# Attention plus gated feed-forward on eight cores: the product with V of two blocks issued together behind every second block's scores

**Trace summary.** How to read it: one execution, slowest core, us unless ns; L and a number is a source line. 1 busy time by engine, 2 the same in 40 slices (tenths; PEclk the granted TensorE clock), 3 DMA queues, 4 the chain that set the end, 5 groups by cost and what they waited for, 6 DMA issues and landing times.

```text
span 1803.6 us, 45174 instructions; the slowest of 8 cores (1792.6 to 1803.6 us)
## 1 busy us (share of the span) xinstructions
PE 1657.6 (92%) x15795; PEld 755.5 (42%) x15795; DVE 1105.4 (61%) x2211; ACT 1206.4 (67%) x1479; POOL 86.1 (5%) x136
## 2 busy tenths in 40 slices
PE   7999999999898989999999999999998998799775
PEld 3444444433444333333434354443344434343444
DVE  1333437956586558766585655894678565866455
ACT  1455677888687867866465548788777886785353
POOL 2000000010000010001000000000100000000001
PEclk8999999999999999999999999999999999999998
DMA  9821236564523590224122215332432334232543
GB/s 159 180 30 40 68 61 139 148 137 114 161 72 84 107 204 19 77 66 141 37 66 64 83 39 163 89 94 84 139 97 75 97 97 140 60 99 64 165 131 129
DMA packets 92840, 181.19 MB, mean 100 GB/s; under 512 B 9680, under 2 KB 17872, under 8 KB 92624
## 3 DMA queue, kind: packets, MB, share of 16 engines
q1 hardware_dynamic: 66960, 121.67, 23.0%
q0 software_dynamic: 25664, 56.63, 15.5%
HBM read 169.88 MB, written 31.46 MB: 112 GB/s over the span
## 4 chain that ended last, share of the span: by engine, by line
PE 66%; DVE 14%; issue 8%; DMA 6%; ACT 5%; DVEq 1%; POOL 0%; ACTq 0%; POOLq 0%
PE psg L559 39%; PE pspv L559 11%; PE psa L559 7%; PE psb L559 5%; PE psds L559 5%; DMA outT<-y 3%; ACT pb L699 2%; DVE aba L831 2%; DMA y<-xT 2%; DVE sa L871 2%; DMA xtb<-xT 2%; DVE sb L889 2%; DVE sf L921 1%; DVE xra L899 1%; DVE lnm L852 1%
## 5 line engine op out<-in xcount | busy, mean ns | idle before, releaser
L699 ACT ACTIVATE pb<-psa 128x1024 bf16<-128x1024 f32 x512 | 522.2, 1020 | 393.6 <-PE psa L559 389.3
L699 ACT ACTIVATE pb<-psb 128x1024 bf16<-128x1024 f32 x512 | 521.6, 1019 | 0.0
L559 PE MATMUL psg<-xtb,wr 128*128 128x512 bf16 (+1 forms) x1472 | 352.7, 377 | 18.6 <-DMA xtb<-xT 7.3
L559 PE MATMUL pspv<-pb,vtb 128*32 128x512 bf16 x4096 | 316.3, 386 | 15.7 <-DVE ta L819 14.3
L831 DVE TENSOR_TENSOR aba<-ta,rc 32x256 bf16<-32x256 f32 x512 | 213.0, 416 | 22.0 <-ACT rc L709 14.2
L559 PE MATMUL psb<-qtb,ktb 64*128 64x512 bf16 x1024 | 197.5, 379 | 27.6 <-ACT pb L699 23.5
L559 PE MATMUL psa<-qtb,ktb 64*128 64x512 bf16 x1024 | 200.7, 388 | 11.2 <-ACT pb L699 11.1
L559 PEld LDWEIGHTS psg<-xtb,wr 128*128 128x128 bf16 x1472 | 129.9, 99 | 180.8 <-issue 70.7
L559 PE MATMUL psds<-pb,one 128*32 128x256 bf16 x4096 | 201.7, 274 | 0.0
L559 PE MATMUL psg<-xra,wr 128*128 128x512 bf16 (+1 forms) x704 | 156.3, 360 | 13.6 <-ACT sg L725 12.2
L559 PEld LDWEIGHTS psds<-pb,one 128*32 128x32 bf16 x4096 | 110.4, 97 | 111.7 <-issue 1.2
(11 more groups left out here) (53 smaller groups left out, 1403.3 us busy)
## 6 DMA issues: line engine op xcount, KB each, us to landing
wr<-wsc SPq DMA_DIRECT2D x408, 256.0 KB, 2.7
y<-xT POOLq DMA_DIRECT2D x32, 512.0 KB, 7.5
wr<-wts POOLq DMA_DIRECT2D x56, 256.0 KB, 6.5
wsc<-wr SPq DMA_DIRECT2D x56, 256.0 KB, 3.4
outT<-y POOLq DMA_DIRECT2D x28, 512.0 KB, 6.8
xtb<-xT POOLq DMA_DIRECT2D x8, 1024.0 KB, 22.5
outT<-y POOLq DMA_DIRECT2D x8, 256.0 KB, 2.9
musb<-mus SPq DMA_DIRECT2D x1, 9.0 KB, 1.8
```

Source lines behind the costliest of these rows:

```text
L559: return pe.matmul(out, lhsT, rhs, start=start, stop=stop, tile_position=tp, skip_group_check=True)
L699: act.activation(PB[:, pb + 1024 * e:pb + 1024 * (e + 1)], SQ[e][:, :], AF.Exp, scale=SCALE).then_inc(exp_done, 1)
```

**Starting point.**

| what | value |
|---|---|
| time, median of 3 runs | 1817.55 us (1803.07 to 1821.99) |
| the profiled execution: its own time | 1805.12 us |
| its span, slowest core | 1803.6 us (cores: 1792.6 to 1803.6) |
| TensorE (PE) busy | 1657.6 us, 92% |
| ScalarE (ACT) busy | 1206.4 us, 67% |
| VectorE (DVE) busy | 1105.4 us, 61% |
| chain that ended last, by engine | PE 66%, DVE 14%, issue 8%, DMA 6%, ACT 5% |

**Task.**

```python
def attn(x, kernel, WO):                       # x: 16 x 2048 x 1024, 16 heads of 64
    q = einsum('bsm,hmd->bhsd', x, kernel[0]); k = ...kernel[1]; v = ...kernel[2]
    scores = einsum('bhsd,bhtd->bhst', q, k) / (64 * 64 * 16)
    out = einsum('bhst,bhtd->bhsd', softmax(scores), v)
    return einsum('bsf,fm->bsm', out.transpose(0, 2, 3, 1).reshape(b, s, 1024), WO[0])

def ffn(x, W_r, W_k, W_v, mu_r, mu_k):
    x_prev = x shifted by one token
    r = sigmoid((mu_r * x + (1 - mu_r) * x_prev) @ W_r.T)
    k = (mu_k * x + (1 - mu_k) * x_prev) @ W_k.T
    return r * (square(relu(k)) @ W_v.T)

x = layernorm(x + attn(x, ...))
x = layernorm(x + ffn(x, ...))
```

**Change tried.** The product of a block no longer follows the scores of the next block. The planner lets two blocks wait, and behind the scores of every second block it places the products of the two blocks before: S0, S1, S2 P0 P1, S3, S4 P2 P3, and so on. The buffer of exponentials holds four blocks instead of two, and ScalarE waits for the product four blocks back instead of two. In the planner's model the second product of a pair costs 0.65 instead of 0.85, and the end that the filler is measured against is that of the last waiting block; the order of the filler is worked out anew from this.

```diff
@@ plan(), product()
-        now["pe"] = max(now["pe"], at["exp", u, b]) + 0.85
+        now["pe"] = max(now["pe"], at["exp", u, b]) + (0.85 if b % 2 == 0 else 0.65)
@@ plan(), loop over blocks
-            end = at["exp", waiting[0][0], waiting[0][1]] if waiting else now["pe"]
+            end = at["exp", waiting[-1][0], waiting[-1][1]] if waiting else now["pe"]
...
-            if waiting:
+            if len(waiting) == 2:
+                product()
                 product()
             waiting.append((u, b))
...
+    product()
     product()
     chain += chain_of(NU - 1)
@@ build_nc()
-        PB = sbt("pb", [128, 2 * 2048], BF16)
+        PB = sbt("pb", [128, 4 * 2048], BF16)
@@ TensorE, "P"
-                        pb = ((g - 1) % 2) * 2048
+                        pb = ((g - 1) % 4) * 2048
@@ ScalarE, "S"
-                        pb = ((g - 1) % 2) * 2048
-                        if g > 2:
-                            act.wait_ge(P_mm, g - 2)
+                        pb = ((g - 1) % 4) * 2048
+                        if g > 4:
+                            act.wait_ge(P_mm, g - 4)
```

**After the run.** Run time went up by 2.6%.

The kernel became slower: 1862.87 us (median of 5) against 1819.49 us (median of 5) for the kernel before on the same chips. Some executions of any kernel take some per cent longer with one die at a lower granted clock; ratios, intervals and times from here on are of the others, and by these the ratio is 1.0263 with a 95% interval of 1.0212 to 1.0314.

What follows compares the result with a forecast made beforehand. The prediction took TensorE as the limit, about 2.3 us a block against two exponentials of 1.02 us on ScalarE. It summed 1817.5 - 26 - 10 + 12 to about 1794 us, range 1765 to 1825.

Steps and rivals of the forecast that it cites:

- The term for changes of array shape: TensorE, between kinds of matmul: one shape change fewer per two blocks saves 0.1 us for each of 256 pairs, 26 us.
- The term for the copy of the bank: Product opening a pair of heads: it comes a block later, so 10 of 14.3 us waiting for VectorE go.
- the sum of the new waits: Odd gaps without a product, and filler at uncleared banks: 12 us of new waits, half the present wait for exponentials.
- the rival: Odd gaps lacking filler: 0.5 us uncovered in 120 of 256 pairs, 60 us, ending near 1841 us; slower by over 1%: 0.15.

**Why the prediction was wrong.**

**The main cause.** With the products in pairs, the gap between an odd block's scores and the next block's holds no product, and there TensorE waited for ScalarE: the scores behind these gaps waited 57.8 us for exponentials, against 13.7 us before (mean of the eight cores); the scores behind the gaps that now hold two products waited 10.8 us, against 19.7. In all, idle time rose by 50 us (143.6 to 193.4): 35 us more waiting for exponentials and 28 us more for filler banks to be cleared, less the 14 us wait for the copy of the product's bank that vanished. Two exponentials take ScalarE 2.04 us, and a gap before held 2.3 us of TensorE work in the stretch looked at; there is little to lend from one gap to the next. That it is ScalarE's time that makes uneven gaps dear was shown with the pairing alone, on an unchanged filler order: 48 us slower with full exponentials (1856.5 against 1808.5 us), with 101.5 of 106.1 us of the waits for exponentials in the gaps without a product, and no slower with exponentials over half the columns (1768.9 against 1774.3 us). Four buffers and a product two blocks behind, but one at a time, cost only 0.5 per cent.

**The planner's new deal of the filler did not make up for it.** I held that the planner would put filler into the gaps that lost their product and that this would cost about 12 us. It did put it there, 7 matmuls against 1 in turn, and it halved the rise of the waits for exponentials: to 69 us instead of the 106 us of the pairs with the old filler. But the waits for the banks went to 63 us instead of 36, and the time is that of the pairs with the old filler (ratios 1.0263 and 1.0272). Filler spent early was missing later: twice in unit 5 three successive gaps had none, where before the first three had 3, 3 and 6, and in the planner's model nothing more was ready there. And runs of filler met banks not yet cleared (a wait of 1.07 us behind 8 filler matmuls in the timeline). The new filler order with the products single again was as slow, 1854.8 us; most of its waits for exponentials, 48.9 of 67.0 us, stand at the gaps dealt for two products. That reading was not tested with short exponentials. With exponentials over half the columns the changed kernel was still 28 us slower than the kernel before with the same short ones, and 34 us slower than the same pairs on the old filler; between those two the banks' waits are 75.8 and 41.9 us. So the loss fell from 2.6 to 1.6 per cent when ScalarE's time was cut, and what is left stays with the new deal. How much of that rest is full banks and how much is empty gaps was not separated.

**The term for changes of array shape was right.** I counted 0.1 us for each of 256 pairs, 26 us. With the pairs alone, the filler order unchanged and the exponentials short, TensorE's busy time fell by 27 us (1645.5 to 1618.2 us, mean of the six cores whose matmul records are complete in both); a slightly higher clock, 0.979 and 0.981 in the mean, makes up to 4 us of that. In the changed kernel the fall shows as only 10 us on core 5, where the lost clock (1 less the granted clock, times the span) rose from 27 to 42 us. The timeline shows the step itself: from the start of the sums with ones to the next product in the same shape 0.22 us, to matmuls of another shape 0.32 us. The Trainium skill, page "TensorEngine Tiling (Array Packing)", section "Key Properties", says that a change of tiling mode drains the engine; these rows agree, with about 0.1 us a change.

**The term for the copy of the bank was larger than stated, and its reason was not enough.** The product's wait went from 14.3 us to none; I had taken 10, because the product that opens a pair of heads comes a block later. With the product two blocks behind but one at a time the wait stayed at 12.9 us; it takes the pairing, which puts two blocks between the last product of a pair of heads and the first of the next.

**The step that failed** is the sum of the new waits, 12 us for what measured 63 us (35 for exponentials, 28 for banks). I had taken half of the 23.5 us that the second scores of a block waited before, a size that nothing in the new order gave. What grew was above all the wait of a block's first scores, 10.6 to 41.1 us in the mean of the cores, which stood in no term of the sum. I had the mechanism, wrote down its price as the rival (0.5 us in each uncovered gap, 1841 us in all if 120 of the 256 pairs were hit), and gave a slower kernel 15 in a hundred, on the belief that the planner's "early" rule (filler is added until the model expects the exponentials to be nearly done) would cover the gaps. That rule looks at one gap at a time, adds only what the model holds ready, and keeps no filler for later gaps. The rival itself was short by 22 us: it had 60 us for the gaps, where the waits rose by 44 us, but neither the longer waits for banks nor the clock.

**A cost that was not in the sum: the clock.** In the traces TensorE's granted clock falls after long waits: in the kernel before, behind 4.4 us without a matmul, it stood at 0.50 for 26 matmuls. On core 5 its mean fell from 0.985 before to 0.977 after, in the median of the cores from 0.984 to 0.973; on core 5 that is up to 15 us beside the waits themselves. It follows the waits only loosely: the pairs on the old filler idled most of all, 207 us, at a clock of 0.981 to 0.986 and as slow. So it is an addition to the loss, not its cause.

**What to carry to other kernels.**

When TensorE waits for another engine's result at fixed points, the work between these points has to cover that engine's time in every gap, not on average; before work is regrouped, compare the shortest gap with it. Grouping matmuls of one array shape saved about 0.1 us a pair here, and was worth taking only where enough other work stood in the gaps: the unit with the projections, whose filler order changed too, went from 265.7 to 259.4 us, while the kernel as a whole lost 2.6 per cent. A list scheduler that is given new constants deals everything anew: test the move and the new deal apart.

**What the runs showed of the hardware.**

The clock falls in a long wait, and the matmuls after it are slow for a while. The kernel before, core 6, around its longest wait (length, TensorE busy, granted clock, DMA):

```profile
1380.00:1385.60 5.60, 5.25 (x60) 1.00 0.17 47
1385.60:1390.00 4.40, 0.01 (x1) 0.72 0.25 60
1390.00:1393.40 3.40, 3.34 (x26) 0.50 0.00 0
1393.40:1400.00 6.60, 6.60 (x79) 0.93 0.38 92
```

After 4.4 us without a matmul the 26 matmuls from 1390.0 ran at 0.50, the lower of the two levels, 1.2 GHz.

In the profiled run of the changed kernel two neighbouring cores, 2 and 3, showed a third level, 0.81, for some 140 us early on, with TensorE busy throughout; the other cores had 1.00 there. Core 3, then core 5:

```profile
40.00:180.00 140.00, 139.39 (x1118) 65.44 (x1116) 44.23 (x87) 63.74 (x71) 6.35 (x12) 0.81 0.43 83
```

```profile
40.00:180.00 140.00, 137.34 (x1316) 69.69 (x1314) 52.30 (x106) 74.69 (x83) 6.36 (x12) 1.00 0.44 89
```

Core 3 did 1118 matmuls there, core 5 did 1316, and the first exponential of unit 1 came at 273.0 us on core 3 against 253.9 on core 5, which is 19 of the 28 us by which core 3 ended behind core 5. The Trainium skill, page "TensorE: Matmul & The Clock Gate", section "Seeing it yourself", tells of such a third state at 81.2% as one that holds a whole die; here cores 0 and 1 of the same die kept 1.00 in that stretch, and the measurement decides. In three of the other four executions of the changed kernel one or two pairs of neighbouring cores had a mean clock of 0.957 to 0.964 as well; the fourth, with every core at 0.971 to 0.978, took 1845.36 us, so up to some 18 us of the measured 1862.87 may be such stretches (an estimate from these two times). Whether the kernel before had them in its executions near 1820 us is not recorded. No run here shows what set it off, and the verdict does not hang on it: the six cores without it in the profiled run took 34 to 49 us longer than the same cores before.
